# A graph-attention kernel: the normalisation shift as two VectorE tensor_tensor operations

### Which function is being tuned?

```python
q, k, v = (x[src] @ qTrans), (x[dst] @ kTrans), (x[dst] @ vTrans)   # 8 heads of 16
expAtt = exp(clip(einsum('ehd,ehd->eh', q, k), -10, 10))
att = expAtt / (segment_sum(expAtt, src)[src] + 1e-08)
res = segment_sum(att[:, :, None] * v, src) + x
out = (res - mean(res)) * rsqrt(var(res) + 1e-06) * ln_scale + ln_bias
y = x + out
result = (y - mean(y)) / sqrt(var(y) + 1e-05)
```

### What does the change do?

Each call of `shift` is replaced by a call of `centre` (mean times reciprocal) and one of `shift` (a tile of zeros minus that product), with a semaphore between them, and GpSimd writes the tile of zeros at the start.

```diff
+        zero = sb("zero", [P, XC], f32)
...
+        centre1, centre2 = sem("centre_1"), sem("centre_2")
...
             pool.memset(eps[:, 1:2], 1e-5)
+            pool.memset(zero[:, :], 0.0)
...
-            def shift(u, o, inv, coef, c):
+            def centre(u, o, inv, centred, c):
 
                 dve.wait_ge(inv, c + 1)
-                dve.scalar_tensor_tensor(stat(u)[:, :, o + 4], stat(u)[:, :, o], -1.0, stat(u)[:, :, o + 3],
-                                         ALU.mult, ALU.mult).then_inc(coef, 1)
+                dve.tensor_tensor(stat(u)[:, :, o + 4], stat(u)[:, :, o], stat(u)[:, :, o + 3], ALU.mult).then_inc(centred, 1)
+
+            def shift(u, o, centred, coef, c):
+
+                dve.wait_ge(centred, c + 1)
+                dve.tensor_tensor(stat(u)[:, :, o + 4], zero[:, :], stat(u)[:, :, o + 4], ALU.subtract).then_inc(coef, 1)
...
                 if previous:
-                    shift(w, 6, inv1, coef1, c - 1)
+                    centre(w, 6, inv1, centre1, c - 1)
+                    shift(w, 6, centre1, coef1, c - 1)
...
                 if old:
-                    shift(v, 16, inv2, coef2, c - 2)
+                    centre(v, 16, inv2, centre2, c - 2)
+                    shift(v, 16, centre2, coef2, c - 2)
```

### What does the profiler show before the change?

The page is one execution under the profiler, slowest core; times in us unless marked ns, Lnnn a source line. Parts: engine busy times, 40 slices in busy tenths (PEclk is TensorE's granted clock), DMA queues, the critical chain, the costliest instruction groups (busy, mean ns, idle before and its releaser), DMA issues.

```text
span 4927.7 us, 91267 instructions
## 1 busy us (share of the span) xinstructions
PE 2866.3 (58%) x17001; PEld 2608.1 (53%) x17002; DVE 3558.0 (72%) x8028; ACT 2904.6 (59%) x8972; POOL 3168.3 (64%) x3290
## 2 busy tenths in 40 slices
PE   0212546666666666666666666666666666666640
PEld 0211326566666656655656666666665666665640
DVE  9999996666666666666666666666666666666678
ACT  7786435555555555555555555555555555555545
POOL 0000007777777777777777777777777777777766
PEclk9555878888888888888888888888888888888875
DMA  1000213333333333333333333333333333333323
GB/s 36 0 0 1 89 63 105 105 105 105 105 105 104 105 104 105 104 105 104 105 104 105 104 105 104 105 104 105 104 105 104 105 105 105 105 105 105 105 90 89
DMA packets 208264, 458.73 MB, mean 93 GB/s; under 512 B 53994, under 2 KB 104678, under 8 KB 208102
## 3 DMA queue, kind: packets, MB, share of 16 engines
q0 software_dynamic: 154752, 422.78, 29.4%
q1 hardware_dynamic: 53478, 35.58, 2.4%
HBM read 438.90 MB, written 19.25 MB: 93 GB/s over the span
## 4 chain that ended last, share of the span: by engine, by line
DVE 35%; POOL 19%; issue 17%; DMA 13%; DVEq 8%; PE 6%; ACT 2%; POOLq 0%; ACTq 0%; SPq 0%
POOL kv L391 19%; DMA kv<-kv_rows,ring_idx 13%; DVE keys L735 6%; DVE keys L736 6%; DVE att L864 6%; DVE prod L860 6%; DVE acc L884 4%; DVEq L232 3%; PE psum L667 3%; DVE wgt L876 3%; DVEq L239 3%; PE psum L657 2%; ACT keys L558 1%; DVEq L884 1%; DVE att L869 1%
## 5 line engine op out<-in xcount | busy, mean ns | idle before, releaser
L391 POOL DMA_INDIRECT kv<-kv_rows,ring_idx x3224 | 3056.6, 948 | 1236.7 <-issue 830.9
L884 DVE TENSOR_TENSOR acc<-acc,psum 128x136 f32 x3224 | 956.6, 297 | 665.0 <-issue 407.9
L667 PE MATMUL psum<-wgt,onehot 128*128 128x136 f32 x6448 | 1194.3, 343 | 224.3 <-DVE acc L884 216.9
L647 PE MATMUL psum<-ident,onehot 128*128 128x128 f32 x3224 | 624.6, 326 | 1189.7 <-ACT onehot L505 1187.0
L667 PEld LDWEIGHTS psum<-wgt,onehot 128*128 128x128 f32 x6448 | 1077.8, 245 | 280.5 <-DVE acc L884 273.0
L647 PEld LDWEIGHTS psum<-ident,onehot 128*128 128x128 f32 x3224 | 422.3, 163 | 1321.0 <-ACT onehot L505 1284.8
L657 PE MATMUL psum<-q_nodes,onehotT 128*128 x6448 | 1119.7, 329 | 0.8 <-issue 0.8
L657 PEld LDWEIGHTS psum<-q_nodes,onehotT 128*128 128x128 f32 x6448 | 1023.5, 240 | 17.4 <-issue 1.2
L499 ACT ACTIVATE distance<-iota,ring_loc 128x128 bf16<-128x128 bf16 x3224 | 1016.7, 386 | 6.0 <-DVE keys L846 6.0
L860 DVE TENSOR_TENSOR prod<-kv,psum 128x512 f32<-128x512 f32 x806 | 553.1, 686 | 576.0 <-DMA kv<-kv_rows,ring_idx 498.5
L519 ACT ACTIVATE onehotT<-psum 128x512 f32<-128x512 f32 x806 | 481.4, 597 | 752.9 <-PE psum L647 752.9
(11 more groups left out here) (103 smaller groups left out, 1312.0 us busy)
## 6 DMA issues: line engine op xcount, KB each, us to landing
kv<-kv_rows,ring_idx POOLq DMA_INDIRECT x3224
kv_rows<-wgt SPq DMA_DIRECT2D x98, 128.0 KB, 1.7
kv<-in_x SPq DMA_DIRECT2D x26, 448.0 KB, 4.3
out<-keys SPq DMA_DIRECT2D x13, 448.0 KB, 3.2
acc<-in_src SPq DMA_DIRECT2D x1, 1562.5 KB, 6.9
acc<-in_dst SPq DMA_DIRECT2D x1, 781.5 KB, 10.0
acc<-in_dst SPq DMA_DIRECT2D x1, 781.0 KB, 8.4
kv<-in_x SPq DMA_DIRECT2D x2, 384.0 KB, 3.7
```

The costliest lines, as they stand in the source:

```text
L391: pool.indirect_dma_start(kv[:, j, t, :], None, kv_dram, bass.IndirectOffsetOnAxis(ap=ring_idx[:, j, t:t + 1], axis=0)).then_inc(gathered[ ...
L647: ins = pe.transpose(T_BANK[:, t * P:(t + 1) * P], onehot[:, j % 4, t * P:(t + 1) * P], ident[:, :])
L667: ins = pe.matmul(seg(j, t), onehot[:, j % 4, t * P:(t + 1) * P], wgt[:, j % 2, t, :], start=True, stop=True)
L884: dve.tensor_tensor(a, a, seg(j, t), ALU.add).then_inc(acc_done, 1)
```

### What were the times without the change?

| | before |
|---|---|
| median of three runs | 4927.38 us (4925.35 to 4927.82) |
| the profiled execution, its own time | 4929.41 us |
| span of the profile | 4927.7 us |
| VectorE busy | 3558.0 us (72%), 8028 instructions |
| GpSimd busy | 3168.3 us (64%), 3290 instructions |
| ScalarE busy | 2904.6 us (59%), 8972 instructions |
| TensorE busy | 2866.3 us (58%), 17001 instructions |
| the shift, L963, 28 times | 37.9 us, 105 to 1882 ns each, median 1504 ns |
| ScalarE idle before L558, ended by L963 | 41.7 us, 16 times |

### What did the forecast say?

The prediction took GpSimd's loop, in turn with VectorE operations with two SBUF inputs, to bound each group of the last stage. It added 8 us for ten groups and about 1 us at the edges; likeliest 4935.5 us, range 4928 to 4940 us.

### Faster or slower?

The kernel needs nearly the same time, 0.27% more.

The changed kernel took 4939.09 us (4937.85 to 4942.47, ten runs), the kernel before, run beside it, 4926.32 us (4925.14 to 4928.94, ten runs). The ratio is 1.0027 with a 95% interval of 1.0017 to 1.0037: slower by 12.8 us, or 0.26%. That it is slower is clear; whether by more than 0.2% is not, since 1.002 lies inside the interval.

What follows compares the result with a forecast made beforehand.

Steps and rivals of the forecast that it cites:

- the first of the two operations would inherit the old wait: In each steady-group shift, the first of the pair keeps the single operation's wait for GpSimd; shifts cost 1.45 and 1.50 us.
- the subtraction would lose its turn in the gap behind its product: Second normalisation: while the subtraction awaits its product's semaphore, GpSimd probably takes the ports until about 4850.57.
- The price of a steady group: ScalarE would start 0.75 to 0.8 us later in each of ten groups of the last stage, 8 us.
- The extra subtraction: The added dependent operation in the chain before ScalarE's start was put at 0.15 us.
- the edges: Groups at the edges of the last stage add 0.15 us for each extra operation, about 1 us.
- the likeliest time: Whole kernel: 4935.5 us forecast as likeliest, or 4930 us if the subtraction slips through as well.
- the odds: Whole kernel: faster 0.06, within 0.2% 0.56, slower 0.38.
- 8 us and 1 us: Ten steady groups starting ScalarE later give 8 us; extra operations in the edge groups give about 1 us.
- The way named to a slower end: Dependent pair costs 0.3 us, not 0.15 us; each of ten groups loses 1 us, ending at 4939 us.
- the range: Whole kernel: forecast to end between 4928 and 4940 us.

### Why was the prediction right, and what it mis-sized?

The main cause: in the pair that replaces the second normalisation's shift, the subtraction arrives after GpSimd has begun its bias addition and waits it out, about 2 us. Three short steps (an operation on 128x56 numbers, called the small operation here, and two reciprocals), which used to start just ahead of the bias addition or run beside it, now come after it, and so does the first normalisation's shift, which used to end with it. A steady group of the last stage takes 10.85 us in place of 10.02. With the tile of zeros and the tile of ones that the small operation reads moved to PSUM, and both operations of every pair still in place, a group took 10.17 us and the kernel 2.7 us more than before, in place of 12.8.

- That the first of the two operations would inherit the old wait: right. The second normalisation's product ended with GpSimd's addition, as the single operation had (1.45 us both times).
- That the subtraction would lose its turn in the gap behind its product: right. It started 0.10 us behind the bias addition in every steady group and took 1.99 us. Before the change the small operation, which needs nothing from the shift, started 0.01 us ahead of the bias addition and took 0.20 us. With the zeros alone in PSUM the subtraction took 0.17 us, but the small operation, now 0.25 us behind the bias addition's start, took 1.89 us and a group 10.78 us: the first operation with two inputs in SBUF that comes after that start waits.
- The Trainium skill (SBUF — State Buffer, "Who interferes with whom") says that a VectorE instruction with two SBUF inputs contends with a GpSimd one that reads SBUF, that one with at most one SBUF input outside the two-port modes does not, and that the order of issue decides who blocks. These runs agree: 1.99 us with the zeros in SBUF, 0.17 us with them in PSUM, in the same place. In the other order it is GpSimd that waits: its multiplication by the scale, begun 0.14 us behind a VectorE addition with two SBUF inputs (4857.68), took 2.85 us, against 2.07 us at the end of the stage (4922.55), where no such addition runs.
- The price of a steady group, 0.75 to 0.8 us forecast, measured 0.83: 0.15 us from the end of the bias addition to the end of the small operation, 0.57 to the end of the first shift's product, 0.20 for its subtraction, 0.03 to ScalarE, less the 0.07 us that ScalarE took before and the 0.05 us by which the bias addition is shorter. The extra subtraction was put at 0.15 us and costs 0.20, which is what the kernel with the first normalisation's pair alone showed (10.22 us a group).
- The term that was too small is the edges: "the groups at the edges add 0.15 us for each extra operation, about 1 us". They cost 3.2 us of the stage's 11.6: 2.0 in the second group, 0.2 in the third and 0.9 at the end. In the second group there is no older group to normalise, and it is the first normalisation's subtraction that falls behind the bias addition. The prediction looked for the gap behind the second shift only; the same gap stands behind the first, and in that group GpSimd goes straight on from its addition to the next bias addition.
- So the likeliest time, 4935.5 us, was 3.6 us short, and the odds leaned towards a change within 0.2% where the medians differ by 0.26%. The prediction's terms, 8 us and 1 us, on the 4927.38 us that it started from give 4936.4; it named a time 0.9 us lower without a reason. The kernel before, run again beside the new one, took 4926.32 us, so the rise to compare with its 9 us is 12.8. The way named to a slower end, a pair that costs 0.3 us in place of 0.15, came out at nearly the measured time, 4939 us, but for another reason: the extra operation cost 0.20 us, and the edges made up most of the rest. That the measured time lies inside the range, 0.9 us below its upper end, is in part luck.

The last stage's growth in the profiles, 11.6 us, leaves 1.2 us of the 12.8 unexplained. Single runs of one kernel differ by more than that, and no run here shows where they lie.

### What carries over to other kernels?

Where VectorE and GpSimd work side by side, ask of every VectorE operation with two SBUF inputs what GpSimd will begin in the gap ahead of it: a dependent pair in place of one operation costs 0.20 us by itself here, but three times that where the gap lets a 2 us GpSimd operation in. Moving one input of such an operation to PSUM took its wait away here (1.99 to 0.17 us); but it had to be done for both such operations up to the next point that waited for GpSimd anyway, since with one alone the wait only moved to the other. And go through the first and last turns of a pipeline by themselves, since another operation may meet the same neighbour there.

### What was not expected of the hardware?

The race between the two engines is narrow. Before the change the small operation, which needs nothing from the shift ahead of it, started only 0.01 us ahead of GpSimd's bias addition (4848.49 and 4848.50) and got through: it took 0.20 us, and the bias addition 2.12 us in place of 2.07. After the change the subtraction has to wait for its product; it starts 0.03 us after the product's end, or 0.04 with GpSimd idle, and that was enough to lose. It was lost every time: the subtraction started 0.10 or 0.11 us behind the bias addition in every steady group, and never slipped through. No run changed that gap alone, by a pair whose second operation doesn't depend on the first; that the gap decides is read from the order of the starts.
